# Gate rows spread through DRAM instead of by selection matmuls, the squared relu moved off GpSimd, and a new order of work inside a half

**Profiler page.** One profiled execution on the slowest core, in us unless ns is written; L12 is line 12 of the kernel. 1 busy time (PEld: TensorE's weight loads), 2 busy tenths in 40 slices (PEclk: granted clock), 3 DMA queues, 4 the chain that ended last, 5 costly groups with the idle time before them and its releaser, 6 DMA issues.

```text
span 1763.5 us, 39449 instructions
## 1 busy us (share of the span) xinstructions
PE 1686.4 (96%) x13560; PEld 1492.8 (85%) x13560; DVE 1384.1 (78%) x3123; ACT 722.0 (41%) x1761; POOL 1092.0 (62%) x1574
## 2 busy tenths in 40 slices
PE   7899999999999999999999999999999999999996
PEld 5788888888888888888888888888888888888885
DVE  4687878787878887877888887888887888787874
ACT  3444333444433444434444434444433444433341
POOL 7176565676565666565666565667566667656564
PEclk9999999999999999999999999999999999999997
DMA  7000000000000000000000000000000000000000
GB/s 224 7 10 13 9 6 12 12 9 12 9 6 12 12 9 12 9 6 12 12 9 12 9 7 11 12 9 12 12 9 6 12 12 9 12 9 6 13 7 7
DMA packets 26378, 26.73 MB, mean 15 GB/s; under 512 B 4320, under 2 KB 22624, under 8 KB 26352
## 3 DMA queue, kind: packets, MB, share of 16 engines
q1 hardware_dynamic: 23888, 26.39, 4.8%
q10 hardware_dynamic: 2464, 0.01, 0.1%
HBM read 18.00 MB, written 8.39 MB: 15 GB/s over the span
## 4 chain that ended last, share of the span: by engine, by line
POOL 37%; PE 34%; issue 18%; DVE 5%; POOLq 2%; ACT 0%; DVEq 0%; ACTq 0%
POOL mh_sc L1229 6%; POOL hid L1239 5%; PE ring L726 5%; POOL hid L1235 4%; PE ring L728 4%; PE ring L727 4%; PE ring L804 4%; PE num_ps L868 4%; PE ring L805 4%; PE ring L806 4%; POOL hid L1240 3%; POOL kact_lo L1179 3%; POOL kact L1173 2%; POOL sr L1199 2%; POOL base L1165 2%
## 5 line engine op out<-in xcount | busy, mean ns | idle before, releaser
L1108 ACT ACTIVATE dec<-sc_ps,cols_aw 128x128 f32<-128x128 f32 x512 | 139.0, 382 | 392.6 <-PE sc_ps L815 392.6
L1193 POOL TENSOR_SCALAR_AFFINE_SELECT dec<-dec 128x1024 f32<-128x1024 f32 x64 | 70.2, 1096 | 179.2 <-ACT dec L1108 169.2
L1199 POOL TENSOR_TENSOR sr<-sr,mhg_all 128x512 f32<-128x512 f32 x64 | 81.8, 1278 | 118.1 <-DVE sk L1451 118.1
L726 PE MATMUL ring<-xc_hi,wk_hi 128*128 128x256 f32 x512 | 148.0, 289 | 0.0
L727 PE MATMUL ring<-xc_lo,wk_hi 128*128 128x256 f32 x512 | 145.3, 284 | 0.0
L728 PE MATMUL ring<-xc_hi,wk_lo 128*128 128x256 f32 x512 | 145.1, 283 | 0.0
L728 PE MATMUL ring<-xc_hi,wq_lo 128*128 128x256 f32 x512 | 144.8, 283 | 0.0
L726 PE MATMUL ring<-xc_hi,wq_hi 128*128 128x256 f32 x512 | 144.8, 283 | 0.0
L727 PE MATMUL ring<-xc_lo,wq_hi 128*128 128x256 f32 x512 | 144.8, 283 | 0.0
L1447 DVE TENSOR_TENSOR sk<-ring,bs_all 128x512 f32<-128x512 f32 x64 | 44.3, 692 | 114.5 <-PE ring L806 114.5
L1185 POOL TENSOR_TENSOR base<-base,xa 128x512 f32<-128x512 f32 x32 | 41.0, 1282 | 144.2 <-DVE xa L1417 144.2
(11 more groups left out here) (263 smaller groups left out, 5930.4 us busy)
## 6 DMA issues: line engine op xcount, KB each, us to landing
xin<-in_L_attn_x_dram SPq DMA_DIRECT2D x32, 256.0 KB, 2.8
out_dram<-base SPq DMA_DIRECT2D x64, 128.0 KB, 1.7
stage<-in_L_attn_W_q_dram SPq DMA_DIRECT2D x1, 1024.0 KB, 7.4
stage<-in_L_attn_W_k_dram SPq DMA_DIRECT2D x1, 1024.0 KB, 10.3
stage<-in_L_attn_W_v_dram SPq DMA_DIRECT2D x1, 1024.0 KB, 6.6
stage<-in_L_attn_W_o_dram SPq DMA_DIRECT2D x1, 1024.0 KB, 8.8
stage<-in_L_attn_W_skip_dram SPq DMA_DIRECT2D x1, 1024.0 KB, 11.0
ul<-in_L_attn_W_up_l_dram SPq DMA_DIRECT2D x1, 512.0 KB, 4.9
```

Source lines behind the costliest of these rows:

```text
L726: pe.matmul(dst, w[0], act[0], start=first, stop=False, skip_group_check=True)
L1108: ins = nc.scalar.activation(dec[:, j, i, :], sc_ps[:, j, i * T:(i + 1) * T], ACT.Exp, scale=-1.0, bias=cols_aw[:, c, hd:hd + 1])
L1199: nc.gpsimd.tensor_tensor(sr[c][:], sr[c][:], mhg_all[:], ALU.mult).then_inc(gain_ready, 1)
```

**Starting point.**

| what | value |
|---|---|
| median of 3 runs | 1764.94 us (1764.36 to 1765.54) |
| profiled execution | 1765.26 us, span 1763.5 us |
| mean granted TensorE clock | 0.991 of full speed |
| busy: PE, DVE, ACT, POOL | 96%, 78%, 41%, 62% of the span |
| DMA, packets over the span | 26378, 26.73 MB, mean 15 GB/s |
| one half (a kact_lo wait of TensorE to the next) | 918.69 to 971.78 us, 53.09 us |
| chain of waits: 8 maxima matmuls, 4 decay matmuls | 0.46 to 0.47 us, 0.23 to 0.24 us |
| chain of waits, r of tile 0 in the half that follows | starts at 978.63 us |
| chain of waits, in turn: r, skip, scores, k transposes, v of tile 0 | 1.4, 2.8, 1.1, 0.45, 1.4 us |
| the numerators' part from the state, then the part from dec | 0.84 us, 1.95 us |
| mean of one on DVE: q_dec, sk, dec (two), v_sb | 675, 692, 681 (two), 686 ns |
| GpSimd: square of kact, its low part | 1423 ns, 1442 ns |

**Computes.**

```python
# mLSTM, per head (8 heads of 64), H*HD = 512
x_t = xn @ W_up_l.T + b_up_l;  r_t = xn @ W_up_r.T + b_up_r
x_c = silu(conv(x_t));         x_skip = x_c @ W_skip.T + b_skip
q, k = heads(x_c @ W_q.T + b_q), heads(x_c @ W_k.T + b_k) / 8
v = heads(x_t @ W_v.T + b_v);  o = sigmoid(x_t @ W_o.T + b_o)
i_pre, f_pre = soft_cap(x_c @ W_i.T + b_i), soft_cap(x_c @ W_f.T + b_f)
def step((c, n, m), (qt, kt, vt, it, ft)):
    m_t = maximum(ft + m, it)
    ie, fe = exp(it - m_t), exp(ft - m_t + m)
    c = fe * c + ie * outer(vt, kt);  n = fe * n + ie * kt
    return (c, n, m_t), (c @ qt) / maximum(sum(n * qt), 1.0)
out = (layernorm_per_head(o * hs) + x_skip) * silu(r_t)
mlstm = out @ W_down.T + b_down + xn
# feed-forward
ffn = sigmoid(xr @ W_r.T) * (square(relu(xk @ W_k.T)) @ W_v.T)
result = x + mlstm + ffn
```

**Modification.** The rows M and g are stored to a DRAM scratch and read back by DMAs that repeat each row over the partitions: M into dec[c] (one buffer for each tile now), g into g_all. The matmuls maxima and decay, their bf16 parts and the selection matrix go. ScalarE exponentiates dec[c] in place, both tiles ahead of the tanh of r and o, and GpSimd masks both tiles ahead of the gain and norm of either. On TensorE the scores of tile 0 wait until ScalarE is done with the first half of its exponentials. The square of kact is done by ScalarE (Square), its low part by VectorE behind the gates' addition. On TensorE the scores come ahead of the k transposes and v; VectorE's order in a tile changes with it. The diff is cut: the constants of the selection matrix and blank lines are left out.

```diff
         front = kind == "body" or h == 0
-        out += [(p, h, 0) for p in ("r", "skip", "decay", "kt", "v")]
-        out += [(p, h, 1) for p in ("o", "r", "skip", "decay", "kt")]
+        out += [(p, h, 0) for p in ("r", "skip", "kt", "v")]
+        out += [(p, h, 1) for p in ("o", "r", "skip", "kt")]
         out += [(p, h + 1, 0) for p in ("xf", "xa")] if front else []
...
         th_r = k_w
-        dec = sb("dec", [T, 2, PAIRS, T])
+        dec = [sb(f"dec{c}", [T, 2, PAIRS, T]) for c in range(2)]
+        g_all = sb("g_all", [T, PAIRS, HALF])
+        rows_dram = nc.dram_tensor("row_scratch", [2, H, HALF], F32, kind="Internal").ap()
         v_sb = sb("v_sb", [T, H * HW])
...
-        row_rem, row_g = row_F, row_i
+        row_g = row_i
         row_m = [sb(f"row_m{h}", [H, 1 + HALF]) for h in range(2)]
         row_M = sb("row_M", [H, HALF])
-        row_mid = sb("row_mid", [H, HALF], BF16)
         rows_aw = sb("rows_aw", [40, HALF])
         cols_aw = sb("cols_aw", [T, 2, 40])
-        m_parts = sb("m_parts", [72, HALF], BF16)
-        g_parts = sb("g_parts", [72, HALF], BF16)
...
         exp_rows_ready = sem("exp_rows_ready")
-        parts_ready = sem("parts_ready")
+        m_saved = sem("m_saved")
+        g_saved = sem("g_saved")
+        m_spread = [sem(f"m_spread{c}") for c in range(2)]
+        g_spread = sem("g_spread")
+        decays_ready = [sem(f"decays_ready{j}") for j in range(2)]
+        q_dec_ready = sem("q_dec_ready")
         sc_filled = [sem(f"sc_filled{j}") for j in range(2)]
...
-        SC_TURNS = (3, 2)
-        SC_USES = (3 * 4 - 1, 2 * 4)
+        SC_TURNS = (2, 1)
+        SC_USES = (2 * 4 - 1, 4)
+        ROW_STEPS = 4
...
                 sp.dma_start(xin[:], x_dram[n]).then_inc(x_loaded, 16)
+            def spread_rows(first, n):
+                sp.wait_ge(dve_front_step, ROW_STEPS * (n + 1))
+                if not first:
+                    for c in range(2):
+                        sp.wait_ge(m_spread[c], 32 * n)
+                sp.dma_start(rows_dram[0], row_M[:]).then_inc(m_saved, 16)
+                sp.wait_ge(m_saved, 16 * (n + 1))
+                for c in range(2):
+                    if not first:
+                        sp.wait_ge(num_filled, 2 * n + (c - 1))
+                    for j in range(2):
+                        rows = rows_dram[0][j:H:2, c * T:(c + 1) * T]
+                        sp.dma_start(dec[c][:, j], rows.partition_broadcast(T)).then_inc(m_spread[c], 16)
+                sp.wait_ge(exp_rows_ready, 2 * n + 2)
+                if not first:
+                    sp.wait_ge(g_spread, 32 * n)
+                sp.dma_start(rows_dram[1], row_g[:]).then_inc(g_saved, 16)
+                sp.wait_ge(g_saved, 16 * (n + 1))
+                if not first:
+                    sp.wait_ge(q_dec_ready, 2 * n)
+                for j in range(2):
+                    p = slice(HD * j, HD * (j + 1))
+                    sp.dma_start(g_all[p], rows_dram[1][j:H:2, :].partition_broadcast(HD)).then_inc(g_spread, 16)
...
                         sp.dma_start(out_dram[tile_of(b, h, c)], base[h][:, c, :]).then_inc(out_stored[c], 16)
+                        if c == 0 and not (last and h == 1):
+                            spread_rows(False, b * 2 + (h + 1))
             load_x(1)
-            with nc.Fori(0, B - 1, engines=[sp.engine], hint_back_edge=True) as b:
+            spread_rows(True, 0)
+            for b in range(B - 1):
                 body(b, False)
...
-            def maxima(b, h, c, n):
-                pe.wait_ge(parts_ready, 2 * n + 1)
+            def scores(b, h, c):
+                t = slice(c * T, (c + 1) * T)
+                if c == 0:
+                    pe.wait_ge(decays_ready[0], tile_of(b, h, 0) + 1)
                 for j in range(2):
                     pe.wait_ge(sc_emptied[j], sc_free(b, h, c, 0, j))
-                    for i in range(4):
-                        mm = pe.matmul(sc_ps[:, j, i * T:(i + 1) * T], sel[:, (2 * i + j) * T:(2 * i + j + 1) * T],
-                                       m_parts[:, c * T:(c + 1) * T], start=i == 0, stop=True, skip_group_check=True)
-                    mm.then_inc(sc_filled[j], 1)
-            def scores(b, h, c):
-                t = slice(c * T, (c + 1) * T)
-                for j in range(2):
-                    pe.wait_ge(sc_emptied[j], sc_free(b, h, c, 1, j))
                 for i in range(PAIRS):
...
-            def decay(kind, b, h, c, n):
-                pe.wait_ge(parts_ready, 2 * n + 2)
-                bank, filled = take(kind, b, ("decay", h, c))
-                for j in range(PAIRS):
-                    at = 2 * j * T + HD
-                    mm = pe.matmul(bank[:, j * T:(j + 1) * T], sel[:, at:at + T], g_parts[:, c * T:(c + 1) * T],
-                                   start=j == 0, stop=True, skip_group_check=True)
-                mm.then_inc(filled, 1)
             def k_tokens(kind, b, h, c):
...
                 pe.wait_ge(num_emptied, t + 1)
-                emptied(kind, b, ("decay", h, c))
+                pe.wait_ge(q_dec_ready, t + 1)
                 for j in range(PAIRS):
...
                 for i in range(2):
-                    pe.wait_ge(sc_emptied[i], sc_free(b, h, c, 2, i))
+                    pe.wait_ge(sc_emptied[i], sc_free(b, h, c, 1, i))
                     for j in range(PAIRS):
                         hd = 2 * j + i
-                        mm = pe.matmul(num_ps[:, i, j * HW:(j + 1) * HW], dec[:, i, j, :],
+                        mm = pe.matmul(num_ps[:, i, j * HW:(j + 1) * HW], dec[c][:, i, j, :],
                                        v_sb[:, hd * HW:(hd + 1) * HW], start=False, stop=True, skip_group_check=True)
...
                             tokens(kind, b, h, c, "o", xa_t[h], wo, KD)
                         tokens(kind, b, h, c, "r", xa_t[h], wr, KD)
-                        maxima(b, h, c, n)
                         tokens(kind, b, h, c, "skip", xc, ws, KP)
-                        decay(kind, b, h, c, n)
+                        scores(b, h, c)
                         k_tokens(kind, b, h, c)
-                        if c == 0:
-                            tokens(kind, b, h, 0, "v", xa_t[h], wv, KD)
-                        scores(b, h, c)
-                        if c == 1:
-                            if front:
-                                transposes_x(kind, b, h + 1, n + 1)
-                            tokens(kind, b, h, 1, "v", xa_t[h], wv, KD)
+                        if c == 1 and front:
+                            transposes_x(kind, b, h + 1, n + 1)
+                        tokens(kind, b, h, c, "v", xa_t[h], wv, KD)
                         numerators(kind, b, h, c)
                         if not (h == 1 and c == 1):
...
-            def front_kact_high(n):
+            def front_kact_high(kind, b, r, n):
+                bank, before = ring_use(kind, b, ("ffn_k", r, 0))
+                act.wait_ge(ring_emptied[bank], before + 1)
+                nc.scalar.activation(flat(kact[:]), flat(kact[:]), ACT.Square).then_inc(kact_ready, 1)
                 act.wait_ge(kact_ready, n + 1)
...
-                    act.wait_ge(parts_ready, 2 * n)
+                    act.wait_ge(g_saved, 16 * n)
                 for i, row in enumerate((row_i, row_f)):
...
             def front_rest(kind, b, r, n):
+                front_kact_high(kind, b, r, n)
                 front_gates_low(kind, b, r, n)
...
                 front_heads(kind, b, r, "q", 0)
-                front_kact_high(n)
                 front_exps(kind, b, r, n)
...
-            def tile(kind, b, h, c, n):
+            def tile_decays(b, h, c, n):
...
                     act.wait_ge(cols_ready, n + 1)
+                act.wait_ge(m_spread[c], 32 * (n + 1))
                 for j in range(2):
-                    act.wait_ge(sc_filled[j], sc_use(b, h, c, 1, j))
                     for i in range(4):
                         hd = 2 * i + j
-                        ins = nc.scalar.activation(dec[:, j, i, :], sc_ps[:, j, i * T:(i + 1) * T], ACT.Exp,
+                        ins = nc.scalar.activation(dec[c][:, j, i, :], dec[c][:, j, i, :], ACT.Exp,
                                                    scale=-1.0, bias=cols_aw[:, c, hd:hd + 1])
-                    ins.then_inc(sc_emptied[j], 1)
+                    ins.then_inc(decays_ready[j], 1)
+            def tile_gates(kind, b, h, c):
...
                     n = b * 2 + h
                     front = not (last and h == 1)
-                    tile(kind, b, h, 0, n)
-                    tile(kind, b, h, 1, n)
+                    for c in range(2):
+                        tile_decays(b, h, c, n)
+                    for c in range(2):
+                        tile_gates(kind, b, h, c)
                     if front:
                         front_x(kind, b, h + 1, n + 1, (h + 1) % 2)
...
-            def front_kact(kind, b, r, n):
-                bank, before = ring_use(kind, b, ("ffn_k", r, 0))
```

(75 more changed lines are left out.)

**Predicted.** TensorE was taken to set the pace: 2.8 us off a 53.1 us half, less 1 us of new wait, gives 1.8 us a half, 58 us, and a little at the start; 1704 us predicted, between 1675 and 1745.

**After the run.** New time over old: 0.954, so faster.

| | before | after |
|---|---|---|
| median | 1764.87 us (4 runs) | 1683.86 us (1682.08 to 1685.25, 4 runs) |
| ratio of after to before | | 0.954, 95% interval 0.9524 to 0.9557 |
| span of the profiled execution | 1763.5 us | 1680.3 us |
| mean granted TensorE clock | 0.991 | 0.993 |
| busy: PE, DVE, ACT, POOL | 96%, 78%, 41%, 62% | 97%, 75%, 45%, 61% |

The last line is read from ScalarE's copies of gt in the two timelines: 115.41 to 1692.14 us before, 113.73 to 1615.85 us after. So 30 halves give 74.6 us, the first 1.7 us, and the end, from gt of half 31 on, the remaining 6.9 us.

What follows compares the result with a forecast made beforehand.

Steps and rivals of the forecast that it cites:

- new cost: TensorE waiting for g through DRAM: up to 3 us of new wait per half, taken as 1 us.
- the matmuls taken off TensorE: Selection matmuls removed from TensorE: 0.45 us for the maxima of a tile and 0.24 us for its decays, 1.4 us per half.
- the wait for kact_lo: TensorE's repeated wait ahead of ffn_v, 1.4 us per half, 43.2 us over 31 halves, removed by moving the square off GpSimd.
- The rival: DRAM round trips slower than the bound: g lands 5 us later, each half loses 3 us net; about 1850 us; slower 0.09.

**Why the prediction was right: two causes of about equal size, and one new cost put in the wrong place.**

The kernel went from 1764.87 to 1683.86 us, 81 us less; 1704 us was forecast, with 1675 to 1745. The direction and both sources of the gain held. The forecast came out 20 us too high because two of its terms were too large and had opposite signs: the matmuls taken off TensorE, and, by more, the new cost that was set against the gain. That cost also stood at the wrong wait.

**The main cause, first part: the wait for kact_lo.** It was forecast that moving the square off GpSimd takes a wait of 1.4 us a half, 43 us in all, off TensorE. The move made alone in the kernel before took 41.6 us off (1763.91 to 1722.31), and undone alone in the kernel after it cost 42.6 us, with 43.0 us of waits for kact_lo back. GpSimd had worked through the norm of tile 1 before it reached the square, and ffn_v stood on TensorE's queue for the result.

**The main cause, second part: TensorE's own matmuls.** It was forecast that the 24 selection matmuls of a half are worth 1.4 us, 45 us in all. All the change without the square saved 38.1 us. With 12 matmuls of that size put back into each tile of the kernel after, they take 0.69 us a tile, 44 us in all, but the time rose by 19.7 us only, since other waits shrank. The timelines of TensorE's weight loads, the kernel with only the square moved against the kernel after, show what the 38.1 us are made of (means of some 30 halves). The r and skip products with the selection matmuls among them went from 5.04 to 4.40 us a tile, 41 us in 64 tiles: that is the forecast term. The stretch from there to the numerators went from 7.39 to 7.01 us for both tiles of a half, 12 us in all: v of tile 1 had waited 0.4 us a half for the ring bank that the decay matmuls used and VectorE emptied late, and without decay that bank is not in use. The forecast did not have this gain. The o product and the wait behind it grew from 1.64 to 2.08 us a half, 14 us in all, and the conv product by under 2 us. 41 and 12 less 16 is 37 us. So 45 us was near the gross price and not the net one. That the 12 us come from the bank is argued from the timelines; ScalarE's earlier exponentials and GpSimd's earlier masks, which are part of the change, were not undone by themselves.

**The new cost.** It was forecast that g, which reaches the partitions through DRAM, lands up to 3 us too late for TensorE and costs 1 us a half, 32 us in all. That term was mis-sized: TensorE's list shows no wait for q_dec and 0.7 us in all for v_sb, and g landed 4.6 us after the first r matmul of the half (890.6 against 886.0), where the landing time of the forecast is 7.4 us after it (984.6 against 977.2, which is 978.6 less the wait of 1.4 us that went). The forecast took 57 ns a packet from a kernel with few and larger ones; the kernel after shows 39 ns, and 18 ns less for 2560 packets on 16 engines are 2.9 us. The 984.6 is itself rough: its terms add up to 984.3 us with three waits of 1.7 us and to 986.0 with four. What TensorE does wait for is the ring bank that ScalarE's relu of ffn_k frees, 12.3 us in 15 halves, 0.4 us a half; the forecast had no such wait. ScalarE does the relu behind the high parts of xc, and with the selection matmuls gone TensorE is at the down product sooner: the wait stayed (11.7 us) with the square back on GpSimd, and went with 12 matmuls a tile put back. With the relu moved ahead of the high parts of xc only 2.4 us came back, for TensorE then waited 12.5 us for the bank of q.

**The rival.** It was said that g 5 us later than forecast would end near 1850 us. It takes much less than 5 us to lose the whole gain: one more small store ahead of g, 1.3 us on the timeline, gave 1787.15 us, 103 us more than the kernel after. TensorE's idle time rose by 51 us and its busy time by 55 us, the latter by its clock, 0.51 in the six us behind the waits. In 24 of 32 halves the delay also put VectorE's first use of g beside GpSimd's mask of tile 1, and q_dec started 2.1 us later, where g itself landed 1.4 us later. In the six halves where g landed ahead of the mask the clock did not fall and a half lost under 1 us. So a late g was priced at its own lateness, and costs more than that once it is more than about 1 us late. The range held because g came in time, with v_sb ready 0.24 us before TensorE read it in the half shown.

**The order inside the tile.** The forecast gave it no term of its own and only named VectorE's early q_dec as a reason for a small cost. With the old order of scores, k transposes and v put back, and VectorE's with it (q_dec still first), the kernel took 1733.71 us, 50 us more than the kernel after and 11 us more than the kernel with only the square moved. So without the new order the way through DRAM would have cost time and not saved it.

**What to carry to other kernels.**

When an engine is 96% busy, look for the one wait that comes once in each round and for what stands ahead of its releaser in that engine's queue; the square and its low part, moved from GpSimd to two engines that had room for them, were worth half of this gain. Work taken off the busiest engine is worth less than its own time where it had been filling a wait, and a bank or buffer that goes with it can be worth something that the profile's list of waits doesn't name. Where a DMA replaces it, read the time from its landing to the last moment at which its data is wanted, with all that the consumer still has to do in between and what runs beside it on other engines, and test that slack by delaying the DMA a little.

**What the runs showed of the hardware.**

TensorE's clock fell after short waits. In the kernel with g 1.3 us later, waits of 0.39 and 1.27 us, with the 1.1 us of small numerator matmuls between them, were followed by a granted clock of 0.51 from 895 to 901 us, the level of 1.2 GHz. Of the 25 halves with a pair of waits like that 21 had such a fall and four had none, so the same waits don't settle it. With the old order inside the tile a fall also followed a single wait, of 1.54 us in one half and of 0.68 us in another, with no other idle time of TensorE in that half. In the kernel before, one wait of about 1.5 us a half among dense matmuls never did that: no stretch of 10 us is below 0.97. A half of the delayed kernel took 51.7 us with these waits and no fall, and up to 56.1 us with one, which makes a late transfer hard to price.

VectorE's short operations on 8 partitions ran at two speeds. The difference of row_m and row_M took 1404 ns with the square on GpSimd and 406 ns with it moved, in the kernel before and in the kernel after alike; the lines are of the kernel before and then of that kernel with the square alone moved:

```profile
L1399 DVE TENSOR_TENSOR row_i<-row_m,row_M 8x256 f32<-8x256 f32 x32 | 44.9, 1404 | 0.0
```

```profile
L1393 DVE TENSOR_TENSOR row_i<-row_m,row_M 8x256 f32<-8x256 f32 x32 | 13.0, 406 | 0.0
```

In the kernel before the operation starts at 970.46 and ends at 971.93 us, and GpSimd's low part of kact runs from 970.21 to 971.65 us. The Trainium skill, "SBUF — State Buffer", section "SBUF: two separate sides", says that a VectorE operation with two SBUF inputs and a GpSimd operation that reads SBUF take turns on a shared pair of ports, and that the later one waits for the whole of the other; the trace agrees.

A copy of 4 columns on VectorE took 0.17 us alone and up to 1.12 us when it started during GpSimd's mask, ending with the mask each time, in 24 halves of the kernel with g delayed. In the kernel after, where g lands ahead of the mask, it never took more than 0.19 us.
